# Layer 1 on a 512-column operand, and layer 2's diagonals and layer 3's factors made per adapter ahead

**Trace summary.** One profiled execution on the slowest core, in us unless ns is written; L12 is line 12 of the kernel. 1 busy time (PEld: TensorE's weight loads), 2 busy tenths in 40 slices (PEclk: granted clock), 3 DMA queues, 4 the chain that ended last, 5 costly groups with the idle time before them and its releaser, 6 DMA issues.

```text
span 638.6 us, 10886 instructions
## 1 busy us (share of the span) xinstructions
PE 627.6 (98%) x4424; PEld 589.7 (92%) x4424; DVE 383.4 (60%) x564; ACT 327.4 (51%) x430; POOL 6.4 (1%) x15
## 2 busy tenths in 40 slices
PE   7999999999999999999999999999999999999996
PEld 6978888888888889999999999999999999999996
DVE  4671422242141257797777777867957958958752
ACT  5341121112010236686686686676776766766551
POOL 1200000000000000000000000000000000000000
PEclk9999999999999999999999999999999999999999
DMA  7722291252213879996875876776776776576411
GB/s 278 317 68 98 92 337 66 67 201 96 67 66 99 262 256 336 389 337 197 320 237 198 309 235 210 286 239 208 294 242 210 296 231 214 179 220 207 128 67 67
DMA packets 49812, 131.31 MB, mean 206 GB/s; under 512 B 5730, under 2 KB 23138, under 8 KB 48738
## 3 DMA queue, kind: packets, MB, share of 16 engines
q1 hardware_dynamic: 45442, 122.75, 56.6%
q10 hardware_dynamic: 4320, 7.87, 3.3%
HBM read 105.43 MB, written 25.17 MB: 204 GB/s over the span
## 4 chain that ended last, share of the span: by engine, by line
PE 92%; DMA 4%; ACT 1%; DVE 1%; SPq 1%; issue 0%; POOL 0%; ACTq 0%
PE sums L325 92%; DMA raw<-in_mask 2%; DMA w_raw<-in_w 1%; DMA x<-x_stage 0%; DVE w_lo L664 0%; ACT w_hi L508 0%; SPq L199 0%; PE sums L415 0%; POOL w_raw L318 0%; DVE in L670 0%; ACT stage L589 0%; ACT in L516 0%; ACT hi_ring L557 0%; DVE x_stage L739 0%; SPq L248 0%
## 5 line engine op out<-in xcount | busy, mean ns | idle before, releaser
L325 PE MATMUL sums<-in,hi_ring 128*128 128x256 f32 x2048 | 266.7, 283 | 1.0 <-ACT hi_ring L557 1.0
L325 PEld LDWEIGHTS sums<-in,hi_ring 128*128 128x128 f32 x2048 | 255.0, 192 | 1.3 <-ACT hi_ring L557 1.2
L765 DVE TENSOR_TENSOR lo_ring<-raw,hi_ring 128x1024 fp32r<-128x1024 f32 x128 | 156.0, 1219 | 24.8 <-ACT hi_ring L557 24.3
L557 ACT ACTIVATE hi_ring<-raw 128x1024 fp32r<-128x1024 f32 x128 | 134.8, 1053 | 30.9 <-PE sums L325 19.9
L325 PE MATMUL sums<-in,lo_ring 128*128 128x256 f32 x1024 | 143.7, 283 | 0.0
L325 PE MATMUL sums<-in,w_hi 128*128 128x512 f32 x512 | 136.2, 398 | 1.7 <-ACT in L516 0.9
L325 PEld LDWEIGHTS sums<-in,lo_ring 128*128 128x128 f32 x1024 | 132.1, 192 | 0.0
L325 PEld LDWEIGHTS sums<-in,w_hi 128*128 128x128 f32 x512 | 93.2, 188 | 19.9 <-issue 1.4
L739 DVE TENSOR_TENSOR x_stage<-sums,x_stage 128x512 fp32r<-128x512 f32 x32 | 22.1, 690 | 130.4 <-ACT x_stage L536 130.4
L536 ACT ACTIVATE x_stage<-sums 128x512 fp32r<-128x512 f32 x32 | 19.1, 598 | 154.8 <-PE sums L325 151.9
L753 DVE TENSOR_TENSOR raw<-raw,w_full 128x1024 f32<-128x1024 f32 x64 | 78.1, 1220 | 27.0 <-ACT raw L546 26.7
(11 more groups left out here) (75 smaller groups left out, 254.3 us busy)
## 6 DMA issues: line engine op xcount, KB each, us to landing
raw<-in_mask SPq DMA_DIRECT2D x64, 512.0 KB, 4.5
raw<-in_w SPq DMA_DIRECT2D x64, 512.0 KB, 4.1
x<-x_stage SPq DMA_DIRECT2D x64, 256.0 KB, 2.7
in<-x SPq DMA_DIRECT2D x8, 2048.0 KB, 9.1
raw_x<-in_x SPq DMA_DIRECT2D x16, 512.0 KB, 6.7
out<-stage ACTq DMA_DIRECT2D x30, 256.0 KB, 3.9
w_raw<-in_w SPq DMA_DIRECT2D x8, 512.0 KB, 11.9
w_full<-in_w SPq DMA_DIRECT2D x8, 512.0 KB, 4.7
```

The costliest lines, as they stand in the source:

```text
L325: mm = pe.matmul(o, w, v, start=first and n == 0, stop=last and n == len(parts) - 1, skip_group_check=True)
L557: act.activation(hi_ring[:, q % RING, :, :], raw[:, q % RAW_RING, :, :], ACT.Copy).then_inc(hi_ready, 1)
L765: dve.tensor_tensor(lo_ring[:, q % RING, :, :].rearrange(flat), raw[:, q % RAW_RING, :, :].rearrange(flat), hi_ring[:, q % RING, :, :].bit ...
```

**Starting point.**

- median time: 639.35 us
- profiled execution: time, span: 640.43 us, 638.6 us
- TensorE matmuls busy: 627.6 us, 98%
- VectorE, ScalarE busy: 383.4 us, 327.4 us
- TensorE's share of the chain that ended last: 92%
- granted clock, mean: 0.999
- first streamed matmul of layer 1 starts: 239.9 us
- DMA busy share, 255 to 275 us: 0.97
- DMA busy share, 100 to 230 us: 0.37
- VectorE busy of the 100 us from 350 to 450 us: 77.8 us
- ScalarE busy of the 100 us from 350 to 450 us: 70.8 us

**Reference program.**

```python
def layer0(x, W, Wr, A, B, lang):        # top-2 gated low-rank adapters beside a dense matrix
    base = einsum('btd,od->bto', x, W)
    gates = softmax_top2(einsum('btd,ed->bte', x, Wr) + 5.0 * one_hot(lang))
    return base + 2.0 * einsum('bter,bte,eor->bto', einsum('btd,erd->bter', x, A), gates, B)

def layer1(x, W, b, coeff, mask):        # one sign matrix of 1024 x 1024 per batch
    return einsum('bsi,oi->bso', x, W) + b + einsum('bsi,bio->bso', x, 2 * mask - 1) * coeff[:, None, None]

def layer2(x, weight, ids):              # 8 adapters of 1024 x 1024, one chosen per batch
    return einsum('bsi,boi->bso', x, weight[ids])

def layer3(x, A, B, ids):                # rank 16, the adapter chosen per batch
    return einsum('bnr,bor->bno', einsum('bni,bri->bnr', x, B[ids]), A[ids])

x = x + layer0(x, ...); x = x + layer1(x, ...); x = x + layer2(x, ...); x = x + layer3(x, ...)
```

**Patch.** Layer 1's two products with the same high weights become one matmul over 512 columns, with the high and the low half of the input side by side. Its sums are then two halves of a bank, so each tile takes a whole bank of the three, and VectorE adds the halves in a second instruction that waits for the first. Layer 2's identity blocks are added by GpSimd once per adapter, for all 8 adapters, while layer 0 runs; the result goes to DRAM and is loaded from there with each tile in a second transfer. Layer 3's factors are likewise split once per adapter during layer 0, stored, and loaded ready by batch. The tile loads of layer 2 bring the diagonal block first, and the order of the inner products follows.

```diff
+TABLE_AT = [(0, 7), (1, 1), (1, 3), (1, 7), (2, 1), (2, 3), (2, 7), (3, 1)]
...
-    return 4 + (PAIRS * t + i // 2) % 3
+    return 4 + (OT * t + i) % 3
...
+    w2_diag = nc.dram_tensor("w2_diag", [EXPERTS, P, OT, P], F32, kind="Internal").ap()
+    a3_table = nc.dram_tensor("a3_table", [EXPERTS, ROWS3, D], F32, kind="Internal").ap()
+    b3_table = nc.dram_tensor("b3_table", [EXPERTS, P, KT * REP * 2 * RANK], F32, kind="Internal").ap()
...
+        diag_sb = sb("diag_sb", [P, OT, P])
+        l1_rest = sb("l1_rest", [P, 2, TOKENS])
...
-                    sp.dma_start(dst, w2[bass.ds(expert, 1), i, :, :].rearrange("e p c -> (e p) c")
+                    sp.dma_start(raw[:, slot, 1:KT, :].rearrange(flat),
+                                 w2[bass.ds(expert, 1), i, :, P:KT * P].rearrange("e p c -> (e p) c")
+                                 ).then_inc(raw_landed[slot], 16)
+                    sp.dma_start(raw[:, slot, 0, :], w2_diag[bass.ds(expert, 1), :, i, :].rearrange("e p c -> (e p) c")
                                  ).then_inc(raw_landed[slot], 16)
...
+            def load_adapter(e):
+
+                if e > 0:
+                    sp.wait_ge(a3_ready, e)
+                    sp.wait_ge(b3_ready, e)
+                    sp.wait_ge(diag_stored, 16 * e)
+                sp.dma_start(diag_sb[:, :, :], w2[e, :, :, 0:P].rearrange("i p c -> p i c")).then_inc(diag_landed, 16)
+                for r in range(2 * REP):
+                    sp.dma_start(a3_raw[RANK * r:RANK * (r + 1), :], a3[e]).then_inc(a3_landed, 16)
+                sp.dma_start(b3_raw[:, :, :].rearrange("p k r -> p (k r)"), b3[e]).then_inc(b3_landed, 16)
...
+            def store_tables(e):
+                sp.wait_ge(diag_ready, e + 1)
+                sp.dma_start(w2_diag[e].rearrange("p i c -> p (i c)"), diag_sb[:, :, :].rearrange("p i c -> p (i c)")
+                             ).then_inc(diag_stored, 16)
+                sp.wait_ge(b3_ready, e + 1)
+                sp.dma_start(b3_table[e], b3_split[:, :, :, :, :].rearrange("p k r h c -> p (k r h c)").bitcast(F32)
+                             ).then_inc(table_stored, 16)
+                sp.wait_ge(a3_ready, e + 1)
+                sp.dma_start(a3_table[e], a3_split[:, :].bitcast(F32)).then_inc(table_stored, 16)
...
             def load_layer3(t, expert):
                 if t > 0:
-                    sp.wait_ge(a3_ready, t)
-                    sp.wait_ge(b3_ready, t)
-                for r in range(2 * REP):
-                    sp.dma_start(a3_raw[RANK * r:RANK * (r + 1), :],
-                                 a3[bass.ds(expert, 1), :, :].rearrange("e r o -> (e r) o")
-                                 ).then_inc(a3_landed, 16)
-                sp.dma_start(b3_raw[:, :, :].rearrange("p k r -> p (k r)"),
-                             b3[bass.ds(expert, 1), :, :].rearrange("e p c -> (e p) c")
-                             ).then_inc(b3_landed, 16)
+                    sp.wait_ge(l3_done, PAIRS * t)
+                sp.dma_start(a3_split[:, :].bitcast(F32),
+                             a3_table[bass.ds(expert, 1), :, :].rearrange("e r o -> (e r) o")).then_inc(a3_loaded, 16)
+                sp.dma_start(b3_split[:, :, :, :, :].rearrange("p k r h c -> p (k r h c)").bitcast(F32),
+                             b3_table[bass.ds(expert, 1), :, :].rearrange("e p c -> (e p) c")).then_inc(b3_loaded, 16)
...
                     store_x1(n, i)
+                    if made < EXPERTS and (n, i) > TABLE_AT[made]:
+                        store_tables(made)
+                        made += 1
+                        if made < EXPERTS:
+                            load_adapter(made)
...
             sp.wait_ge(ids_landed, 16)
+            sp.wait_ge(diag_stored, 16 * EXPERTS)
+            sp.wait_ge(table_stored, 32 * EXPERTS)
             expert = id_of(0)
...
+            for e in range(EXPERTS):
+                pool.wait_ge(diag_landed, 16 * (e + 1))
+                pool.tensor_tensor(diag_sb[:, :, :], diag_sb[:, :, :],
+                                   ident[:, :].unsqueeze(1).to_broadcast([P, OT, P]), ALU.add).then_inc(diag_ready, 1)
...
             def streamed(q, o, halves):
-                slot, i = q % RING, TILES[q][2]
+                slot, (layer, _, i) = q % RING, TILES[q]
+
+                ks = [(i + k) % KT if layer == 2 else k for k in range(KT)]
                 pe.wait_ge(hi_ready, q + 1)
                 for k in range(KT):
-                    product(o, [(hi_ring[:, slot, k, :], halves[:, 0, k, :]), (hi_ring[:, slot, k, :], halves[:, 1, k, :])],
-                            i % 2 == 0 and k == 0, False)
+                    w = hi_ring[:, slot, k, :]
+                    product(o, [(w, halves[:, 0, ks[k], :]), (w, halves[:, 1, ks[k], :])], i % 2 == 0 and k == 0, False)
                 pe.wait_ge(lo_ready, q + 1)
-                product(o, [(lo_ring[:, slot, k, :], halves[:, 0, k, :]) for k in range(KT)], False, True, tile_done)
+                product(o, [(lo_ring[:, slot, k, :], halves[:, 0, ks[k], :]) for k in range(KT)], False, True, tile_done)
...
             def layer1(q, t, i):
                 if i == 0:
                     pe.wait_ge(in1_landed[t % 2], 16 * (t // 2 + 1))
-                pair = PAIRS * t + i // 2
-                if i % 2 == 0 and pair >= 3:
-                    pe.wait_ge(in2_lo_ready, 2 * (pair - 3) + 2)
-                streamed(q, half_of(l1_bank(t, i), i), in1[t % 2])
+                g = OT * t + i
+                if g >= 3:
+                    pe.wait_ge(in2_lo_ready, g - 2)
+
+                slot, halves, sums1 = q % RING, in1[t % 2], bank[l1_bank(t, i)]
+                pe.wait_ge(hi_ready, q + 1)
+                for k in range(KT):
+                    product(sums1, [(hi_ring[:, slot, k, :], halves[:, :, k, :])], k == 0, False)
+                pe.wait_ge(lo_ready, q + 1)
+                product(sums1[:, 0:TOKENS], [(lo_ring[:, slot, k, :], halves[:, 0, k, :]) for k in range(KT)],
+                        False, True, tile_done)
...
             def layer3_rank(t):
-                pe.wait_ge(b3_ready, t + 1)
+                pe.wait_ge(b3_loaded, 16 * (t + 1))
...
+            def evacuate1(t, i):
+                act.wait_ge(tile_done, PLACE[1, t, i] + 1)
+                act.activation(in2[t % 2][:, 0, i, :], bank[l1_bank(t, i)][:, 0:TOKENS],
+                               ACT.Identity, bias=bias_sb[:, i:i + 1]).then_inc(in2_hi_ready, 1)
...
-            def split_layer3(t):
-                act.wait_ge(b3_landed, 16 * (t + 1))
-                if t > 0:
-                    act.wait_ge(l3_done, PAIRS * t)
+            def split_adapter(e):
+                act.wait_ge(b3_landed, 16 * (e + 1))
+                if e > 0:
+                    act.wait_ge(table_stored, 32 * e)
                 for r in range(REP):
                     op = act.activation(b3_split[:, :, r, 0, :], b3_raw[:, :, :], ACT.Copy)
                 op.then_inc(b3_hi_ready, 1)
-                act.wait_ge(a3_landed, 16 * 2 * REP * (t + 1))
+                act.wait_ge(a3_landed, 16 * 2 * REP * (e + 1))
                 act.activation(a3_split[:, :], a3_raw[:, :], ACT.Copy).then_inc(a3_hi_ready, 1)
...
                     evacuate0(n, i)
+                    if (n, i) in TABLE_AT:
+                        split_adapter(TABLE_AT.index((n, i)))
...
-                else:
-                    dve.wait_ge(raw_landed[slot], 16 * (q // RAW_RING + 1))
-                    dve.tensor_tensor(raw[:, slot, i, :], raw[:, slot, i, :], ident[:, :],
-                                      ALU.add).then_inc(full_ready, 1)
...
-            def evacuate1(t, p):
-                dve.wait_ge(in2_hi_ready, OT * t + 2 * p + 2)
-                for i in (2 * p, 2 * p + 1):
-                    dve.scalar_tensor_tensor(
-                        out=in2[t % 2][:, 1, i, :],
-                        in0=bank[l1_bank(t, i)][:, (i % 2) * TOKENS:(i % 2 + 1) * TOKENS],
-                        scalar=bias_sb[:, i:i + 1], in1=in2[t % 2][:, 0, i, :].bitcast(F32),
-                        op0=ALU.add, op1=ALU.subtract).then_inc(in2_lo_ready, 1)
+            def evacuate1(t, i):
+                g = OT * t + i
+                sums1 = bank[l1_bank(t, i)]
+                dve.wait_ge(in2_hi_ready, g + 1)
+                if g >= 2:
+
+                    dve.wait_ge(in2_lo_ready, g - 1)
+                dve.scalar_tensor_tensor(
+                    out=l1_rest[:, g % 2, :], in0=sums1[:, 0:TOKENS],
+                    scalar=bias_sb[:, i:i + 1], in1=in2[t % 2][:, 0, i, :].bitcast(F32),
+                    op0=ALU.add, op1=ALU.subtract).then_inc(l1_rest_ready, 1)
+                dve.wait_ge(l1_rest_ready, g + 1)
+                dve.tensor_tensor(in2[t % 2][:, 1, i, :], sums1[:, TOKENS:2 * TOKENS], l1_rest[:, g % 2, :],
+                                  ALU.add).then_inc(in2_lo_ready, 1)
...
+    def diagonal_first(w):
+
+        w = w.reshape(EXPERTS, OT, P, KT, P)
```

(51 more changed lines are left out.)

**Effect.**

| | before | after |
|---|---|---|
| median time | 639.32 us | 652.23 us |
| profiled span | 638.6 us | 651.2 us |
| TensorE matmuls | 4424 | 3912 |
| granted clock, mean | 0.999 | 0.988 |

What follows compares the result with a forecast made beforehand. TensorE was taken to bound the kernel. The opening of layer 1 ending 3.3 us later, against 4.7 us gained in the other 53 tiles and 0 us for layer 0, gave about -1.4 to -2 us: 637.4 us, range 633.5 to 641.

Steps and rivals of the forecast that it cites:

- the term for layer 0: Layer 0: about 2.3 MB more per adapter on idle transfers, four banks of slack for TensorE; counted as 0 us.
- on idle transfers: Layer 0: about 2.3 MB more per adapter would use idle transfers; 0 us, though splits might hold up the next x.
- The other side: Layer 0: adapter loads delay the split of x before the gating products twice, 2 to 3 us each; 642 us.
- The price of the wide matmuls: Layer 1: one wide matmul for two narrow ones saves 11 ns; 512 of them make 5.7 us.
- The opening of layer 1: First 11 tiles: tile 7 starts at 263.6 instead of about 260.9 us; the stretch ends about 3.3 us later.
- Layer 1's part: Layer 1: the opening's loss against 4.7 us gained by the other 53 tiles, net about -1.4 to -2 us.

**Why the prediction was wrong.**

- **Main cause: in layer 0 the split of the next x stood behind the split of an adapter that hadn't landed.** ScalarE and VectorE work in order, so both waited for the adapter's load while TensorE came to need x. The changed kernel lost 13.2 us before layer 1 began, 253.10 against 239.94 us. With only the place of the adapter's split changed on ScalarE and VectorE, and all extra traffic kept, layer 1 began at 240.81 us and the kernel took 640.10 us instead of 652.23. With the tables part alone (diagonals and factors made in layer 0) it took 653.25 us, with layer 1's part alone 638.75.
- **The step that failed is the term for layer 0: "four banks of slack there; I count 0 us".** The prediction put the added work of layer 0 at nothing because TensorE has four PSUM banks to run ahead in. The banks buffer TensorE against a late evacuation. They do nothing for the next x, which TensorE needs at a fixed place, for the gating product. That input had its own slack: its last quarter was split from 102.64 us before the change, and TensorE came to need it at 115.8 us, some 12 us after it was ready. The change moved it by 17.1 us, to 119.73. The way from the last store of x1 at 102.89 us to the end of that split at 120.96 us is 18 us: the stores of x1 (1.2), the store of the diagonals (4.4), the issues ahead of B's factor (3.5), its landing (4.7), and the splits on two engines (4.2). These links could have been listed beforehand; their sizes here are those of the trace after.
- **The transfers were not idle where it counted.** The prediction put the added load "on idle transfers", and over 100 to 230 us the DMA engines were indeed only 0.37 busy before. But the added stores and loads come in bursts: from 100 to 115 us the engines are 0.93 busy after, and B's factor of 64 KB takes 4.7 us to land, against a median of 2.8 us before. With the adapter's split moved behind the split of x the engines were as busy (0.89), and layer 0 lost 0.87 us: the bursts alone cost little.
- **Each wait cost more than itself.** The first wait was 5.1 us, and layer 0 was 7.9 us late behind it (the next step of full-width products starts at 128.80 instead of 120.93 us). The second was 3.5 us, of 5.3 lost. Behind the first the granted clock was 0.50 from 120 to 125 us, the 1.2 GHz level, with pairs of wide products at 1.15 us instead of 0.68. This agrees with the Trainium skill, TensorE: Matmul & The Clock Gate, Part 1: The HAM clock gate, which gives 1.2 GHz for an idle array and 2.4 GHz for a busy one. So 8.6 us of waits made 13.2 us. The sizes vary between kernels with the same layer 0: with the tables part alone the two waits were 3.3 and 3.0 us and layer 0 lost 10.8 us.
- **The other side was named, and priced too low.** The prediction's way to a slower kernel was this one, x's split delayed twice, at 2 to 3 us each and 642 us, and it gave all slower outcomes together a chance of 0.17. The waits were 5.1 and 3.5 us, the stretches at the lower clock behind them added about 4.5, and the time was 652.2.
- **The price of the wide matmuls was right.** 11 ns for each pair of narrow matmuls made one were forecast from layer 0's own pace, 5.7 us in all. Five batches take 3.45 us less, 0.086 us per tile of eight pairs, which is 10.8 ns per pair and 5.5 us over 64 tiles.
- **The opening of layer 1 was right in mechanism and somewhat too large.** Of its first 11 tiles, tile 7 was to start 2.7 us later and the stretch to end 3.3 us later, because its bank waits for tile 4's evacuation, which stands behind a late mask on VectorE. With layer 1's part alone tile 7 came 1.35 us later and the 11 tiles took 2.6 us more; with the split of x first 1.8 and 2.2 us; in the changed kernel 1.8 and 3.0. Of the 1.35 us that are missing from the 2.7, 0.35 is the start that the prediction took for the kernel before (260.9 us, where the trace has 261.25), and most of the rest is a mask that came earlier: VectorE completes tile 8 19.39 us behind the first streamed matmul, and 20.34 us in the kernel before. The evacuation takes 0.93 us on VectorE, near the 1.0 of the forecast. VectorE's pace in the tiles behind was 3.12 us per tile, not 3.3. Part of the 2.6 and of the 3.0 is a lower clock behind the wait of tile 7 (granted 0.79 and 0.68 in the 5 us around it); with the split of x first the clock stayed at 1.00 behind a wait of 2.94 us. That the bank wait costs this is shown: with a fourth bank for 16 tiles and the split of x first, the stretch up to layer 3's first product was 2.9 us shorter than with three banks, and the kernel took 636.50 us against 639.20 before, ratio 0.9959.
- **Layer 1's part gave a little less than forecast:** -1.4 to -2 us forecast, -1.0 us measured with that part alone (638.75 against 639.76 us, ratio 0.9983, interval 0.9971 to 0.9995).
- **A term was missing at the end.** The last batch takes 0.94 us more. With layer 1's part alone it takes no more than before (23.00 us), so this too comes with the tables. In the trace, SyncE loads layer 3's ready factors only once the batch before has used them (issued at 624.33 us), and the last three tiles of layer 2 queue behind that; ScalarE waits 6.7 us for the diagonal block of one. In the kernel before the raw factors had a buffer apart from the split ones. No run takes this order away, so it is read from the trace and not shown by an experiment.

**What to carry to other kernels.**

When work is moved into a stage with idle engines, find each in-order instruction stream that it enters, and what comes behind it there. The added work is free only if its own input (store, issues, landing) is there when its turn comes, or if nothing with a deadline follows. Put what another engine is waiting for first and the optional work behind it: here that one order was worth 12 us. An average of the DMA engines over a long stretch says little about a burst inside it. When one tile takes the room of two, check how many tiles back the next owner of a bank must wait, also where one rotation passes into another.

**What the runs showed of the hardware that wasn't expected.**

- VectorE and GpSimd kept each other out. In the run that loaded layer 3's factors ahead of the diagonals, a subtraction of VectorE from two SBUF operands took 3.30 us instead of 1.22 when it started 0.17 us after a GpSimd addition of 2.39 us (113.36 against 113.19): it ends 1.08 us after that addition, nearly its own length. Earlier in the same run another such subtraction takes 2.82 us and ends 1.08 us after a GpSimd addition too, and that addition, begun while VectorE was in a subtraction of the same kind, takes 3.12 us instead of 2.39. This agrees with the Trainium skill, SBUF — State Buffer, SBUF: two separate sides, which calls the port pair that the two share an exclusive lock, held for the whole instruction.
- SyncE needs 0.42 us and more to issue each of the six small copies of A's factor (64 KB each): 3.0 us for the six in the changed kernel, on the path of the wait, and 4.6 us in the run that loaded layer 3's factors first, which issued them while stores were still under way.
